# Split of small tables by the write of ScalarE, with more slots for raw tables and another turn order

## The edit

ScalarE now writes `tab_hi` straight from the raw table, so that the rounding of its write to fp32r makes the leading part; before, VectorE first cleared the low 12 bits into `top`, and ScalarE copied that. VectorE subtracts `tab_hi` from the raw table. The buffers `top` are gone. The raw tables that take turns have five places instead of three, and the small weights load later. ScalarE makes the leading parts of five tables before it copies the first look out. In every unit but the first, turns 2 and 3 of the odd tile come one look sooner, and turn 4 comes before the third quarter of the first layer instead of after it.

```diff
+    LEADING = (0, 1, 2, 3, 4, 6, 5, 7, 8, 9)
...
-        raw_slots = [table_at(spare, 0), table_at(spare, CH * D), table_at(gram_flat, 2 * CH * D)]
+        raw_slots = [table_at(spare, i * CH * D) for i in range(2)] + [table_at(gram_flat, i * CH * D) for i in range(3)]
         whole_raw = [table_at(w1[:].rearrange("p c f -> p (c f)"), 0), table_at(pairs[:].rearrange("p a c q -> p (a c q)"), 0),
                      table_at(h1[:].rearrange("p f q -> p (f q)"), 0)]
         in_turn = [k for k in range(K) if k not in WHOLE]
-        raw = [whole_raw[WHOLE.index(k)] if k in WHOLE else raw_slots[in_turn.index(k) % 3] for k in range(K)]
-        top = [table_at(gram_flat, 0), table_at(gram_flat, CH * D)]
...
+        def hi_count(k):
+
+            return LEADING.index(k) + 1
+
+        def lo_count(k):
 
             return looked.index(k) + 1
...
-                return [("turn", u, 1, 0), ("turn", u, 1, 1), ("look", u + 1, 0), ("look", u + 1, 1),
-                        ("turn", u, 1, 2), ("look", u + 1, 2), ("turn", u, 1, 3), ("turn", u, 1, 4)]
+                return [("turn", u, 1, 0), ("turn", u, 1, 1), ("look", u + 1, 0), ("turn", u, 1, 2),
+                        ("look", u + 1, 1), ("turn", u, 1, 3), ("look", u + 1, 2), ("turn", u, 1, 4)]
...
-                if k not in WHOLE and in_turn.index(k) >= 3:
-                    sp.wait_ge(lo_ready, in_turn.index(k) - 2)
+                if k not in WHOLE and in_turn.index(k) >= len(raw_slots):
+                    sp.wait_ge(lo_ready, in_turn.index(k) - len(raw_slots) + 1)
...
-            for k in range(6):
+            for k in range(8):
                 load_raw(k)
             load_dense(0, 0)
-            load_raw(6)
-            load_small_weights()
-            load_raw(7)
+            load_raw(8)
             sp.wait_ge(ids_t_ready, UNITS)
             sp.dma_start(ids_rows.rearrange("u k q -> k u q"), ids_t.rearrange("k (u q) -> k u q", u=UNITS)
                          ).then_inc(ids_rows_stored, 16)
-            load_raw(8)
+            load_raw(9)
             sp.wait_ge(ids_rows_stored, 16)
             load_ids_near(1)
-            load_raw(9)
             load_dense(0, 1)
+            load_small_weights()
...
-            def lead(k):
-
-                i = split_count(k) - 1
-                dve.wait_ge(raw_landed[k], 32)
+            def split(k):
+
+                dve.wait_ge(hi_ready, hi_count(k))
                 if k in WHOLE:
                     dve.wait_ge(hot_looked, look_count(0, k))
-                    dve.wait_ge(hi_ready, i)
-                    dve.wait_ge(lo_ready, i)
-                elif i >= 2:
-                    dve.wait_ge(hi_ready, i - 1)
-                nc.vector.tensor_scalar(top[2 if k in WHOLE else i % 2][:VP].bitcast(I32), raw[k][:VP].bitcast(I32),
-                                        -(1 << LOW_BITS), None, ALU.bitwise_and).then_inc(top_ready, 1)
-
-            def rest(k):
-
-                i = split_count(k) - 1
-                dve.wait_ge(top_ready, i + 1)
-                if k in WHOLE:
-                    dve.wait_ge(hi_ready, i + 1)
-                nc.vector.tensor_tensor(tab_lo[:VP, k], raw[k][:VP], top[2 if k in WHOLE else i % 2][:VP], ALU.subtract
+                nc.vector.tensor_tensor(tab_lo[:VP, k], raw[k][:VP], tab_hi[:VP, k].bitcast(F32), ALU.subtract
                                         ).then_inc(lo_ready, 1)
-
-            def split(k):
-                lead(k)
-                rest(k)
...
-                    dve.wait_ge(hi_ready, len(in_turn))
+                    dve.wait_ge(lo_ready, len(in_turn))
...
                 if u == 0:
+                    split(WHOLE[0])
                     dense_out(u, 1)
-                    lead(WHOLE[0])
-                    compare(u + 1, 6)
-                    rest(WHOLE[0])
-                else:
-                    compare(u + 1, 6)
-                    compare(u + 1, 7)
+                compare(u + 1, 6)
+                compare(u + 1, 7)
+                if u > 0:
                     dense_out(u, 1)
                 gram_out(u, 1)
                 if u == 0:
-                    lead(WHOLE[1])
-                    compare(u + 1, 7)
-                    rest(WHOLE[1])
+                    split(WHOLE[1])
                 compare(u + 1, 8)
                 if u == 0:
-                    lead(WHOLE[2])
+                    split(WHOLE[2])
                 compare(u + 1, 9)
-                if u == 0:
-                    rest(WHOLE[2])
...
             def hi_out(k):
-                i = split_count(k) - 1
-                act.wait_ge(top_ready, i + 1)
-                nc.scalar.copy(tab_hi[:VP, k], top[2 if k in WHOLE else i % 2][:VP]).then_inc(hi_ready, 1)
+                act.wait_ge(raw_landed[k], 32)
+                nc.scalar.copy(tab_hi[:VP, k], raw[k][:VP]).then_inc(hi_ready, 1)
...
-            hi_out(0)
+            for k in LEADING[:5]:
+                hi_out(k)
             look_out(0, 0)
-            hi_out(2)
             for g in range(4):
                 cnt = min(2, UNITS - 1 - 2 * g)
                 act.wait_ge(ids_turned, g + 2)
                 nc.scalar.copy(ids_t[:, (2 * g + 1) * Q:(2 * g + 1 + cnt) * Q], ids_bank(g)[0:K, 0:cnt * Q]
                                ).then_inc(ids_t_ready, cnt)
+            hi_out(6)
             look_out(0, 1)
             turn_out(0, 0, 0)
-            hi_out(4)
-            hi_out(6)
+            hi_out(5)
+            hi_out(7)
             look_out(0, 2)
             turn_out(0, 0, 1)
-            hi_out(7)
+            hi_out(8)
             make_relative(1)
-            hi_out(8)
             look_out(0, 3)
             turn_out(0, 0, 2)
             hi_out(9)
...
                 turn(u, 1, 1)
                 look(u + 1, 0)
+                turn(u, 1, 2)
+                look(u + 1, 1)
+                turn(u, 1, 3)
                 if u > 0:
-                    look(u + 1, 1)
-                    turn(u, 1, 2)
                     look(u + 1, 2)
                     layer1(u - 1, 0, 8)
-                    turn(u, 1, 3)
-                    layer1(u - 1, 8, 12)
                     turn(u, 1, 4)
-                    layer1(u - 1, 12, 16)
+                    layer1(u - 1, 8, 16)
                 else:
-                    turn(u, 1, 2)
-                    look(u + 1, 1)
-                    turn(u, 1, 3)
                     turn(u, 1, 4)
```

More of the change, by code:

```diff
@@ L17 @@
 MAX_ROUND = 4
-LOW_BITS = 12
 BLOCKS = 4
@@ L151, in dlrm_tower @@
         in_turn = [k for k in range(K) if k not in WHOLE]
-        raw = [whole_raw[WHOLE.index(k)] if k in WHOLE else raw_slots[in_turn.index(k) % 3] for k in range(K)]
-        top = [table_at(gram_flat, 0), table_at(gram_flat, CH * D)]
+        raw = [whole_raw[WHOLE.index(k)] if k in WHOLE else raw_slots[in_turn.index(k) % len(raw_slots)] for k in range(K)]
         look_ps = psum("look_ps", [P, RING, 512], F32)
@@ L156, in dlrm_tower @@
         mlp_ps = psum("mlp_ps", [P, 2, 2, Q], F32)
-        top.append(table_at(mlp_ps[:].rearrange("p b f q -> p (b f q)"), 0))
         ids_first_landed = sem("ids_first_landed")
@@ L180, in dlrm_tower @@
         ids_relative = sem("ids_relative")
-        top_ready = sem("top_ready")
         hi_ready = sem("hi_ready")
@@ L219, in look_count @@
             return K * u + (looked if u else looked_first).index(k) + 1
-        def split_count(k):
+        def hi_count(k):
+            return LEADING.index(k) + 1
+        def lo_count(k):
             return looked.index(k) + 1
@@ L383, in _ @@
                 if u == 0:
-                    sp.wait_ge(lo_ready, split_count(WHOLE[0]))
+                    sp.wait_ge(lo_ready, lo_count(WHOLE[0]))
                     load_pair_weights(0)
-                    sp.wait_ge(lo_ready, split_count(WHOLE[1]))
+                    sp.wait_ge(lo_ready, lo_count(WHOLE[1]))
                 shuffle(u)
@@ L688, in _ @@
                 look_out(u + 1, 0)
+                turn_out(u, 1, 2)
+                look_out(u + 1, 1)
+                turn_out(u, 1, 3)
                 if u > 0:
-                    look_out(u + 1, 1)
-                    turn_out(u, 1, 2)
                     look_out(u + 1, 2)
                     h1_out(u - 1, 0)
-                    turn_out(u, 1, 3)
                     turn_out(u, 1, 4)
@@ L697, in _ @@
                 else:
-                    turn_out(u, 1, 2)
-                    look_out(u + 1, 1)
-                    turn_out(u, 1, 3)
                     turn_out(u, 1, 4)
-                    hi_out(WHOLE[0])
                     look_out(u + 1, 2)
@@ L707, in _ @@
                 turn_out(u + 1, 0, 1)
-                if u == 0:
-                    hi_out(WHOLE[1])
                 look_out(u + 1, 3)
@@ L712, in _ @@
                 turn_out(u + 1, 0, 3)
-                if u == 0:
-                    hi_out(WHOLE[2])
                 look_out(u + 1, 4)
@@ L751, in look @@
                     if u <= 1:
```

(4 more changed lines are left out.)

## The program it belongs to

```python
e = jnp.stack([tbl_0[ids[:, 0]], ..., tbl_25[ids[:, 25]]], axis=1)      # 2048 x 26 x 128
T = jnp.concatenate([r_dense[:, None, :], e], axis=1)                    # 2048 x 27 x 128
Z = jnp.einsum('bnd,bmd->bnm', T, T)
z = Z[:, iu0, iu1]                                                       # 351 pairs above the diagonal
h = jnp.concatenate([z, r_dense], axis=1)
h = jnp.maximum(h @ W_top1 + b_top1, 0.0)                                # 479 x 512
h = jnp.maximum(h @ W_top2 + b_top2, 0.0)                                # 512 x 256
y = h @ W_top3
```

## Baseline

| what | value |
|---|---|
| time, median of 3 runs | 364.22 us (363.85 to 364.27) |
| the profiled execution | 366.39 us; its span 364.6 us |
| TensorE busy | 342.3 us, 94% |
| GpSimd busy | 258.7 us, 71% |
| VectorE busy | 222.6 us, 61% |
| ScalarE busy | 173.5 us, 48% |
| mask on VectorE, SBUF to SBUF (L441) | seven, about 0.7 us each; one begins at 35.99 us |
| mask on VectorE, written to PSUM (L441) | three, about 1.2 us each |
| subtraction on VectorE (L450) | ten, about 1.22 us each; one begins at 36.70 us (both inputs in SBUF), one at 68.58 us (one input in PSUM) |

### Its profile

The page is one execution under the profiler, slowest core; times in us unless marked ns, Lnnn a source line. Parts: engine busy times, 40 slices in busy tenths (PEclk is TensorE's granted clock), DMA queues, the critical chain, the costliest instruction groups (busy, mean ns, idle before and its releaser), DMA issues.

```text
span 364.6 us, 9897 instructions
## 1 busy us (share of the span) xinstructions
PE 342.3 (94%) x4042; PEld 318.2 (87%) x4042; DVE 222.6 (61%) x786; ACT 173.5 (48%) x220; POOL 258.7 (71%) x263
## 2 busy tenths in 40 slices
PE   3997898979999999999999999999999999999895
PEld 2887798869989899989989999999989999998794
DVE  3989868976826476474935667384935677344131
ACT  4368637552376134661466225761466335461511
POOL 6788777777777777777777777777777777777100
PEclk9999999989999999999999999999999999999999
DMA  7996232354425511355125511254125411253230
GB/s 210 265 245 192 56 131 58 96 140 121 157 59 135 175 49 51 84 138 148 52 59 130 172 56 52 76 146 150 54 59 123 110 50 53 73 149 92 55 43 21
DMA packets 45878, 39.07 MB, mean 107 GB/s; under 512 B 32930, under 2 KB 39113, under 8 KB 45834
## 3 DMA queue, kind: packets, MB, share of 16 engines
q1 hardware_dynamic: 36014, 21.40, 21.9%
q0 software_dynamic: 8192, 16.79, 17.2%
q10 hardware_dynamic: 1628, 0.25, 0.5%
HBM read 32.40 MB, written 6.02 MB: 105 GB/s over the span
## 4 chain that ended last, share of the span: by engine, by line
PE 78%; DVE 6%; ACT 6%; DMA 5%; POOL 2%; issue 2%; ACTq 0%; SPq 0%; DVEq 0%
PE look_ps L756 33%; PE gram_ps L782 14%; PE mlp_ps L802 13%; PE look_ps L766 7%; PE mlp_ps L812 5%; DVE hot L467 4%; PE look_ps L747 3%; DMA rows<-in_tbl_dram,ids_all 3%; POOL rows L421 2%; ACT T L618 2%; ACT T L610 1%; DMA dots_last<-gram 1%; ACT tab_hi L586 1%; DMA ids_all<-in_ids_dram 1%; DMA pairs<-dots_last 1%
## 5 line engine op out<-in xcount | busy, mean ns | idle before, releaser
L421 POOL DMA_INDIRECT rows<-in_tbl_dram,ids_all x240 | 239.5, 998 | 73.2 <-issue 72.6
L467 DVE TENSOR_SCALAR hot<-ids_near 125x256 fp32r<-125x256 f16 x640 | 147.8, 302 | 45.4 <-PE look_ps L756 39.6
L756 PE MATMUL look_ps<-hot,tab_hi 125*128 125x256 f32 x616 | 154.6, 291 | 7.6 <-DVE hot L467 4.3
L756 PE MATMUL look_ps<-hot,tab_lo 125*128 125x256 f32 x616 | 150.4, 284 | 0.0
L756 PEld LDWEIGHTS look_ps<-hot,tab_hi 125*128 125x128 f32 x616 | 118.1, 192 | 10.5 <-issue 3.7
L756 PEld LDWEIGHTS look_ps<-hot,tab_lo 125*128 125x128 f32 x616 | 118.4, 192 | 0.1
L618 ACT COPY T<-look_ps 128x384 f32<-128x384 f32 (+1 forms) x80 | 84.1, 1100 | 57.5 <-PE look_ps L766 57.5
L610 ACT COPY T<-look_ps 128x512 f32<-128x512 f32 x32 | 38.7, 1210 | 78.4 <-PE look_ps L756 78.4
L491 DVE COPY gram<-gram_ps 128x432 f32<-128x432 f32 x64 | 38.7, 607 | 41.8 <-PE gram_ps L782 35.8
L782 PEld LDWEIGHTS gram_ps<-T 128*54 128x54 f32 x2048 | 54.3, 130 | 8.8 <-issue 4.3
L782 PE MATMUL gram_ps<-T 128*54 128x54 f32 x2048 | 57.7, 215 | 2.4 <-DVE gram L491 1.6
(11 more groups left out here) (72 smaller groups left out, 136.9 us busy)
## 6 DMA issues: line engine op xcount, KB each, us to landing
dots<-gram SPq DMA_DIRECT2D x28, 182.2 KB
ids_near<-ids_rows SPq DMA_DIRECT2D x7, 640.0 KB
rows<-in_tbl_dram,ids_all POOLq DMA_INDIRECT x240, 2.6
T<-in_tbl_dram SPq DMA_DIRECT2D x5, 448.0 KB
pairs<-dots SPq DMA_DIRECT2D x14, 117.0 KB
rows<-in_r_dense_dram SPq DMA_DIRECT2D x16, 64.0 KB
gram<-in_tbl_dram SPq DMA_DIRECT2D x2, 448.0 KB
pairs<-dots SPq DMA_DIRECT2D x7, 104.0 KB
```

What stands on the lines that cost most here:

```text
L421: pool.indirect_dma_start(rows[:, t % 2, place[n], :], None, tables[n - 1], bass.IndirectOffsetOnAxis(ap=index[:, n - 1:n].bitcast(U32), a ...
L467: eq = nc.vector.tensor_scalar(hot[:VP, at % 2, c], ids_near[:VP, u % 2, k], float(c), None, ALU.is_equal)
L756: mm = pe.matmul(dst, w[:VP, k, c], hot[:VP, slot, c], start=(c == 0 and half == 0), stop=(c == CH - 1 and half == 1))
```

## On the chip

New time over old: 0.9943, so faster.

The changed kernel takes 362.27 us (median of 39 runs, 360.65 to 366.13), the kernel before 364.41 us (39 runs, 363.53 to 365.51). The ratio is 0.9943, with a 95% interval of 0.9931 to 0.9956: 2.1 us faster. Two executions of the changed kernel, at 366.06 and 366.13 us, count as slow and are not in the ratio. The profiled execution of the changed kernel took 362.11 us; its span is 360.3 us. The one of the kernel before, at 366.39 us, lies 2 us above its median, so the two traces differ by 4.3 us, twice what the medians do, and differences of single traces are read with that in mind.

A forecast was written before the change was run, and what follows sets the result against it. The prediction took TensorE's work and GpSimd's gathers as two paths of almost the same length that end together. It summed 364.2 - 0.9 (kernel end) + 0.2 (gathers) = 363.5 us, range 361.8 to 365.2.

The forecast's parts named there:

- Two paths of almost the same length: Whole kernel: TensorE's work and GpSimd's gathers, 1.31 us each busy and idle together, end together.
- Where they meet: At 160.89 us the last round of an even tile waits for rows; last gather starts 337.49, its transpose 341.02.
- The start gets about 4 us shorter: TensorE's first 80 us: ten masks leave VectorE, table slots free up; low-part wait 2.3 us, with comparison waits 4 us.
- Most of the start's gain returns as a wait for rows, at most 0.9 us can be kept: Kernel end: rows come no earlier, so TensorE gains at most from last rows' landing to 341.02, 0.9 us.
- The gathers shift by +0.2 us, as five masks give back 1.8 us and three late subtractions cost 2.0: Gathers overlapping VectorE: five masks give back 5 x 0.37 us, three SBUF-only subtractions cost 3 x 0.65 us, sum +0.2.
- The earlier turns of odd tiles count as nothing: Odd tiles: their earlier turns were counted as nothing in the sum.

The follow-up runs named there:

- the split alone: Changed kernel with the turn order of the kernel before, keeping ScalarE's direct `tab_hi` write and five places: 362.98 us, ratio 0.9956; with one gather fewer per tile 0.9929.

## Review

### Why the prediction was right

The prediction said 363.5 us within 361.8 to 365.2, faster at 0.45. The median is 362.27 us: in the range, and faster. The gain is three times the 0.7 us forecast. That the number fell into the range is in part luck: the mechanism, two paths of one length, was right, but three of the terms behind the sum were not, and they are judged one by one.

**The main cause.** TensorE's own chain of work got 5.4 us shorter (364.61 to 359.24 us when the gathers are kept out of the way by leaving one out per tile), and the gathers, a second path of the same length, took 3.0 us of that back; 2.1 us were left. The chain's gain has two parts, which add up: the split and the places for raw tables alone gave 0.71%, the turn order alone 0.77%, both 1.48%, all with one gather per tile left out and against the kernel before with all of them.

**Two paths of almost the same length.** Right. One says that only from seeing both moved: holding the gathers up by 2.1 us made the kernel before 2.1 us slower, and sparing one gather per tile made it no faster (364.61 us against 364.37 for the kernel before run beside it). Neither the share of busy time (GpSimd 71%) nor the waits for rows (1.2 us in all) shows this; the 77.1 us of idle time of GpSimd put down to issue do.

**Where they meet.** Misread. The prediction took the wait at 160.89 us for the last round of an even tile and put its cap on the gain at the end of the kernel. The transposes at 160.89 are the first round of an odd tile: the second layer follows them, as the order of that round has it. They wait for their last gather, begun 4.09 us before:

```profile
156.80 1.03 POOL L421 DMA_INDIRECT rows<-in_tbl_dram,ids_all  x1 [0.30 <-issue]
...
161.27 1.03 PE L812 MATMUL mlp_ps<-w,h 128*128 128x256 f32 x4
```

In the six traces with all gathers, TensorE waits for rows 13 times: ten times at this round, three times at the round after it, and never at the last round, which comes 3.5 to 4.6 us behind its gather. In the late units of the kernel before, both paths run at one pace: a unit of two tiles takes TensorE 41.1 us and its 32 gathers 41.0 to 41.2 us. In the changed kernel TensorE needs 40.7 to 40.8 us and the gathers 40.8 to 41.1, so that TensorE catches up with them: the distance from the last gather of this round to its transposes shrinks from 5.17 us at 117 us to 4.43 us at 321 us.

```profile
316.77 0.94 POOL L421 DMA_INDIRECT rows<-in_tbl_dram,ids_all  x1 [0.30 <-issue]
...
321.20 0.49 PE L733 MATMUL look_ps<-ident,rows 128*128 128x128 f32 x3
```

**The start gets about 4 us shorter.** Right for one stretch, too high for the start as a whole. Between 66 and 85 us, with fewer gathers, 3.7 to 4.4 us go: there TensorE had waited 1.9 us for the low part of a late table and 0.8 us for a comparison and had then run at a lower clock (0.91 in the mean); the changed kernel waits for neither. Earlier than that nothing was gained: with the masks gone, ScalarE's queue became the limit, and its last high part came so late that TensorE waited 2.5 us at 41.72. The first block of products ended 0.3 to 2.8 us later than before, by the pair of traces that one compares. So by the products of tile 2 the gain was 3.8 us for the whole change and 2.6 us for the split alone, with fewer gathers, and 0.1 us in the two profiled executions with all of them (83.83 against 83.95 us).

**Most of the start's gain returns as a wait for rows, at most 0.9 us can be kept.** Right in kind, wrong in size. Of TensorE's 5.4 us, 2.1 were kept; of the split's share alone, 1.6 of 2.3 us. The cap of 0.9 us was the distance that TensorE was to close behind the last gather, and it did not close: the last round of transposes follows the start of the last gather by 3.53 us before and 3.68 us after. In the four executions of kernels with all gathers and no delay, the time is the start of the last gather and 28.8 to 29.0 us (366.39 and 337.49, 364.9 and 336.09, 363.52 and 334.69, 362.11 and 333.11); with the gathers held up at the start it is 29.4 and 29.8 us. What let the kernel gain more than the cap is that the gathers themselves came sooner, the next term.

**The gathers shift by +0.2 us, as five masks give back 1.8 us and three late subtractions cost 2.0.** This is the term that was mis-sized. In the first 100 us, what the gathers took above 0.95 us each sums to 6.5 to 9.7 us in five traces with the old split (mean 8.0) and to 4.3 to 9.0 us in five with the new one (mean 6.7): 1.3 us less, with much scatter. The part up to 50 us falls from 5.8 to 4.2 us, 1.6 us, close to the 1.8 predicted for the masks. The part from 50 to 100 us goes from 2.2 to 2.6 us, which is within its scatter, where the prediction had put 2.0 us more. It charged all three late subtractions with 0.65 us each; in the profiled execution one of them held a gather for 0.48 us and the other two cost 0.1 each. It also left out the masks into PSUM: in three traces of the old split a gather that began 0.2 to 0.4 us before the end of such a mask was held about 1 us or more. Which gather meets which instruction changes from run to run.

**The earlier turns of odd tiles count as nothing.** Wrong. They take 2.0 us out of TensorE's chain, 0.3 to 0.35 us in each of six units. Before, two looks stood together, and TensorE waited for VectorE's next comparison four times, 0.9 us in all; with the new order it never did. The rest of the 2.0 us goes with idle weight loads, 2.3 us before and 0.4 after, whose cause the trace does not name. With all gathers in place the order alone gave 1.7 us of 364.6.

**What stays open.** The turn order alone is 1.7 us faster with all gathers, though holding the gathers of the kernel before up by 2.1 us cost the full 2.1 us. Its interval (0.9931 to 0.9970) leaves room for a gain of 1.1 us, and for luck in the gathers of few runs. Also, the profiled execution of the changed kernel has no wait of a transpose for rows at all: against the execution with fewer gathers it is 1.7 us late by the first products, before any gather was left out and with a lower clock (0.79 in the mean from 40 to 48 us), 2.6 us by the products of tile 2 (83.83 against 81.23) and 2.9 us by those of tile 14. So nearly all of its distance comes from the start. That the gathers are what holds the median back rests on the timed runs with fewer and with later gathers. Why the changed kernel scatters over 5.5 us and the one before over 2 is open too; its four slowest executions (365.03 to 366.13 us) all have its lowest mean clock, 0.991, which only one of the others has, and no timed run of the kernel before whose clock is on record.

The Trainium skill, SBUF — State Buffer, section "Who interferes with whom", says that VectorE shares a pair of SBUF ports with GpSimd, which one holds for a whole instruction. The trace agrees for the masks: in the kernel before, the gather begun at 35.46 us ended 0.12 us after the mask over it, and the figure that the Trainium skill has for a DMA issued by GpSimd under a VectorE copy (same page, section "A bandwidth-pool intuition that's wrong (but worth ruling out)": blocked until VectorE's end and about 115 ns) is the same. The Trainium skill also says in "Who interferes with whom" that a VectorE instruction with two SBUF inputs stands only against GpSimd's reads, and infers that such a subtraction does not stall the making of DMA descriptors. Here gathers are held: the one begun at 33.71 us under such a subtraction took 1.71 us instead of 0.95, while one under a subtraction with an input in PSUM took 1.02. The measurement decides.

### What to carry to other kernels

An engine that never waits and is never waited for can still be a limit: add its busy time and its issue time, and if that runs to the end of the kernel, move it by experiment both ways, a delay and a part of its work left out, before summing what another engine's chain would gain. Look for the place where the two paths meet in every tile, not only at the end. Two gains on one chain add up only as long as the second path has slack. Where work moves from a crowded engine to a quieter one, look for the place in the new queue where it stands: here ScalarE's order put the last early high part behind a rewrite of `ids_near` (2.44 us) and two copies, and TensorE waited 2.5 us.

### What the runs showed of the hardware

A gather that begins inside a VectorE subtraction with both inputs in SBUF ends about 0.82 us after that subtraction (those begun at 24.46, 30.64, 33.71, 39.55 and 73.25 us in the changed kernel), whatever its own start; so it is held up to 1.0 us (the one begun at 24.46 took 1.96 us). A gather that begins inside a mask from SBUF to SBUF does the same (turn order alone: begun at 30.46 in the mask that ended at 31.07, 1.43 us). One gather broke this rule: with the split alone and fewer gathers, the one begun at 61.82 us, 0.22 us before the end of a subtraction, took 3.77 us, up to 0.12 us after the end of the 16 comparisons that followed. In three traces a gather that began 0.2 to 0.4 us before the end of a mask into PSUM took 1.93 to 2.14 us; in the kernel before these are the ones begun at 59.72 and 72.16 us, and both ended 0.12 us after the eight comparisons behind the mask. Other gathers begun there were not held (turn order alone with fewer gathers: 60.21 us, 0.94 us). One that has begun 0.53 us before a mask from SBUF to SBUF starts ends 0.12 us after the mask:

```profile
35.99 0.68 DVE L441 TENSOR_SCALAR gram<-T 125x1024 int32<-125x1024 int32 x1
```

This mask of the kernel before ended at 36.67, and the gather that had begun at 35.46 ended at 36.79. Two gathers that had begun 0.13 us before a mask took 1.03 us and ended 0.22 us after it (18.04 and 28.67 us in the same trace).

TensorE's clock can fall to the lower level for about 3 us after a wait, or not: after the same wait for `hot` it was 0.50 from 42 to 45 us in the changed kernel and 1.00 throughout with fewer gathers, where the wait was even longer (3.4 us against 2.5).
